# Float32r causal masks, and row sums of the diagonal quads on TensorE, in an attention kernel

## The diff under test

The masks, the identity used with them and the zeros become float32r (made as float32, then copied). The row maxima are split into two float32r parts instead of three bf16 parts, and turned by float32 transposes instead of bf16 matmuls. BY_PE takes each diagonal quad and, from group 4 on, one full quad. The banks of pv and sums are cleared by a zero matmul where a group's first quad on that bank is diagonal. The row sums of a quad run directly ahead of its pv, no longer between its blocks, and the fold of a group runs directly behind the pv of the next quad. GpSimd adds no diagonal quads and forms accs once its last quad of the group is added.

```diff
@@ -90,24 +90,28 @@
-    K["identb"] = sb("identb", [P, P], BF16)
-    K["mask_q"] = sb("mask_q", [P, P], BF16)
-    K["mask_k"] = sb("mask_k", [P, P], BF16)
+    K["identr"] = sb("identr", [P, P], F32R)
+    K["mask_q"] = sb("mask_q", [P, P], F32R)
+    K["mask_k"] = sb("mask_k", [P, P], F32R)
...
-    K["zeros"] = sb("zeros", [P, G], BF16)
+    K["zeros"] = sb("zeros", [P, P], F32R)
...
+            for to, frm in ((K["identr"], K["ident"]), (K["mask_q"], upper), (K["mask_k"], lower),
+                            (K["zeros"], blank)):
+                own.step(pool.tensor_copy(to[:, :], frm[:, :]))
@@ -788,12 +794,12 @@
     RING = 6
     BANKS = 2
     MX_BANKS = 3
-    BY_PE = {0: (0,), 3: (2,), 4: (2,), 5: (2, 4), 6: (2, 4), 7: (2, 4, 6)}
+    BY_PE = {0: (0,), 1: (1,), 2: (2,), 3: (3,), 4: (2, 4), 5: (2, 5), 6: (3, 6), 7: (3, 7)}
     COPY_AT = 2
-    NEGATE_STEPS = 3
+    NEGATE_STEPS = 1
     FOLD_LAG = 2
     ROWS = 3 * HD
-    MROWS = 3
+    MROWS = 2
     LOADS = 7 * DMA
     LAST_HEAD_GROUPS = 4
 
@@ -806,6 +812,7 @@
     by_pool = [q not in BY_PE.get(g, ()) for g, q in quads]
     pooled_groups = [g for g in range(NG) if any(p for p, quad in zip(by_pool, quads) if quad[0] == g)]
     summed_groups = sorted(BY_PE)
+    last_pooled = {g: max(q for q in range(g) if q not in BY_PE[g]) for g in pooled_groups}
 
     def pool_quads(n):
 
@@ -842,7 +849,7 @@
     for n in range(2 * QUADS):
         if ended(n):
             at = n + 2
-            while folded(at) or at in rows_at:
+            while folded(at) or folded(at + 1) or at in rows_at:
                 at += 1
             rows_at[at] = ended(n)
     assert max(rows_at) < 2 * QUADS
@@ -860,8 +867,7 @@
         pt = [sb(f"p{b}", [P, TPG, G], F32) for b in range(RING)]
         pmax = [sb(f"pmax{b}", [P, TPG, NG], F32) for b in range(2)]
         gmax = [sb(f"gmax{b}", [P, TPG], F32) for b in range(2)]
-        rest = sb("rest", [P, TPG], F32)
-        nm = [sb(f"nm{b}", [P, TPG, MROWS], BF16) for b in range(2)]
+        nm = [sb(f"nm{b}", [P, TPG, MROWS], F32R) for b in range(2)]
         acc = [sb(f"acc{b}", [P, 2, G], F32) for b in range(2)]
         accs = [sb(f"accs{b}", [P, G], F32) for b in range(2)]
         ot = [sb(f"ot{b}", [P, G], F32) for b in range(2)]
@@ -954,7 +960,7 @@
                 last = pe.matmul(mx[c % MX_BANKS][:, 0:w], qst[b][0:ROWS, q], kst[b][0:ROWS, kc * G:kc * G + w],
                                  start=True, stop=not diag)
                 if diag:
-                    last = pe.matmul(mx[c % MX_BANKS][:, w - P:w], K["identb"][:, :], K["mask_q"][:, :],
+                    last = pe.matmul(mx[c % MX_BANKS][:, w - P:w], K["identr"][:, :], K["mask_q"][:, :],
                                      start=False, stop=True)
                 last.then_inc(mx_ready, 1)
 
@@ -962,8 +968,8 @@
 
                 pe.wait_ge(nm_ready, gg + 1)
                 for t in range(TPG):
-                    last = pe.matmul(misc[0:MROWS, t * P:(t + 1) * P], nm[g % 2][:, t, :], K["identb"][:, :],
-                                     start=True, stop=True)
+                    last = pe.transpose(misc[0:MROWS, t * P:(t + 1) * P], nm[g % 2][:, t, :].bitcast(F32),
+                                        K["ident"][:, :])
                 last.then_inc(nmt_ready, 1)
 
             def scores(m, r, b, quad, j, gg):
@@ -977,29 +983,39 @@
                 last = pe.matmul(bank[:, w], kst[b][0:ROWS + MROWS, kb * P:(kb + 1) * P],
                                  qst[b][0:ROWS + MROWS, g * G + w.start:(g + 1) * G], start=True, stop=not diag)
                 if diag:
-                    last = pe.matmul(bank[:, w.start:w.start + P], K["identb"][:, :], K["mask_k"][:, :],
+                    last = pe.matmul(bank[:, w.start:w.start + P], K["identr"][:, :], K["mask_k"][:, :],
                                      start=False, stop=True)
                 last.then_inc(st_ready, 1)
 
+            def clear(bank):
+
+                pe.matmul(bank[:, :], K["zeros"][:, :], K["zeros"][:, :].unsqueeze(1).to_broadcast([P, TPG, P]),
+                          start=True, stop=False, skip_group_check=True)
+
+            def clear_banks(i, n, b, quad, gg):
+
+                g, q = quad
+                if q == g and q == BY_PE[g][0]:
+                    pe.wait_ge(sums_copied, nth(summed_groups, i, b, g) + 1)
+                    clear(sums)
+                if q == g and q == 0:
+                    pe.wait_ge(o_copied, gg + 1)
+                    clear(pv)
+
             def per_quadrant(bank, r, quad, weights, first):
 
                 g, q = quad
-                if first and g == 0:
-
-                    pe.matmul(bank[:, :], K["zeros"][:, 0:P], K["zeros"][:, :], start=True, stop=False,
-                              skip_group_check=True)
                 for j in range(TPG):
                     w = width(quad, j)
                     last = pe.matmul(bank[j * HD:(j + 1) * HD, w], weights(j), pt[r % RING][:, j, w],
-                                     start=(first and g > 0), stop=(q == g), skip_group_check=True)
+                                     start=(first and q < g), stop=(q == g), skip_group_check=True)
                 return last
 
             def add_exps(i, n, r, b, quad):
 
                 g, q = quad
                 pe.wait_ge(p_ready, TPG * (n + 1))
-                if q == BY_PE[g][0]:
-
+                if q == BY_PE[g][0] and q < g:
                     pe.wait_ge(sums_copied, nth(summed_groups, i, b, g) + 1)
                 last = per_quadrant(sums, r, quad, lambda j: K["ones_hd"][:, :], q == BY_PE[g][0])
                 if q == BY_PE[g][-1]:
@@ -1009,7 +1025,7 @@
 
                 g, q = quad
                 pe.wait_ge(p_ready, TPG * (n + 1))
-                if q == 0:
+                if q == 0 and g > 0:
                     pe.wait_ge(o_copied, gg + 1)
                 last = per_quadrant(pv, r, quad, lambda j: vh[b][:, TPG * q + j, :], q == 0)
                 last.then_inc(pv_done, 1)
@@ -1079,21 +1095,23 @@
                         if c == 0:
                             pe.wait_ge(qkv_loaded[h % 2], LOADS * (i + 1 + h // 2))
                         max_chunk(2 * MAXES * i + p, h % 2, c)
+                        if j == TPG - 1:
+                            clear_banks(i, n, b, quad, gg)
                         if j == TPG - 1 and n in rows_at:
                             h, g = rows_at[n]
                             misc_free()
                             last_misc = ("rows", group0 + h * NG + g)
                             turn_maxima(last_misc[1], g)
-                        if j == 1 and not by_pool[n % QUADS]:
-                            add_exps(i, quad0 + n, n, b, quad)
-                        if j == 0 and folded(n):
-                            h, g = folded(n)
-                            misc_free()
-                            last_misc = ("fold", group0 + h * NG + g)
-                            fold_group(i, h, last_misc[1], g)
                         if j == TPG - 1 and folded(n):
                             turn_group(last_misc[1])
+                    if not by_pool[n % QUADS]:
+                        add_exps(i, quad0 + n, n, b, quad)
                     values(quad0 + n, n, b, quad, gg)
+                    if folded(n + 1):
+                        h, g = folded(n + 1)
+                        misc_free()
+                        last_misc = ("fold", group0 + h * NG + g)
+                        fold_group(i, h, last_misc[1], g)
                 misc_free()
                 last_misc = ("fold", group0 + 2 * NG - 1)
                 fold_group(i, 1, last_misc[1], NG - 1)
@@ -1238,7 +1256,7 @@
 
             def adds(quad):
                 g, q = quad
-                return 4 if q == g else 1 if q == 0 else 2
+                return 1 if q == 0 else 2
 
             def negate(own, gg, g):
 
@@ -1248,10 +1266,8 @@
                     pool.wait_ge(nmt_ready, gg - 1)
                 pool.sem_inc(pool_gate, 1)
                 own.step(pool.tensor_copy(parts[:, :, 0], m[:, :]))
-                own.step(pool.tensor_tensor(rest[:, :], m[:, :], parts[:, :, 0], ALU.subtract))
-                pool.sem_inc(pool_gate, 1)
-                own.step(pool.tensor_copy(parts[:, :, 1], rest[:, :]))
-                pool.tensor_tensor(parts[:, :, 2], rest[:, :], parts[:, :, 1], ALU.subtract).then_inc(nm_ready, 1)
+                pool.tensor_tensor(parts[:, :, 1], m[:, :], parts[:, :, 0].bitcast(F32),
+                                   ALU.subtract).then_inc(nm_ready, 1)
 
             own = Own(pool, pool_step)
             for g in range(LAST_HEAD_GROUPS):
@@ -1269,13 +1285,7 @@
                     gg = group0 + b * NG + g
                     e, a = pt[n % RING], acc[g % 2]
                     if by_pool[n % QUADS]:
-                        if q == g:
-
-                            for j in range(TPG):
-                                pool.wait_ge(p_ready, TPG * (quad0 + n) + j + 1)
```

(28 more changed lines are left out.)

## What the kernel has to compute

```python
q = q * cos + _rotate_half(q) * sin
k = k * cos + _rotate_half(k) * sin
scores = jnp.einsum('bhqd,bhkd->bhqk', q, k) / norm
causal = jnp.tril(jnp.ones((S, S), dtype=bool))[None, None]
scores = jnp.where(causal, scores, jnp.finfo(scores.dtype).min)
attn = jax.nn.softmax(scores, axis=-1)
out = jnp.einsum('bhqk,bhkd->bhqd', attn, v)
```

## Where the time went without the edit

| | |
|---|---|
| time, median of 3 runs (us) | 3709.22 (3709.18 to 3710.91) |
| profiled execution: time, span (us) | 3712.33, 3710.3 |
| mean granted TensorE clock, share of full | 0.961 |
| TensorE matmuls busy (us, share of the span) | 3369.2 (91%) |
| TensorE weight loads busy | 1918.1 (52%) |
| VectorE busy | 2339.2 (63%) |
| GpSimd busy | 2220.2 (60%) |
| ScalarE busy | 1794.7 (48%) |

### Profiler output for the unedited kernel

The page is one execution under the profiler, slowest core; times in us unless marked ns, Lnnn a source line. Parts: engine busy times, 40 slices in busy tenths (PEclk is TensorE's granted clock), DMA queues, the critical chain, the costliest instruction groups (busy, mean ns, idle before and its releaser), DMA issues.

```text
span 3710.3 us, 68032 instructions
## 1 busy us (share of the span) xinstructions
PE 3369.2 (91%) x19569; PEld 1918.1 (52%) x19569; DVE 2339.2 (63%) x4058; ACT 1794.7 (48%) x3487; POOL 2220.2 (60%) x1917
## 2 busy tenths in 40 slices
PE   4767669999999799999999999999999999999998
PEld 3555548888888544444444444444444444444444
DVE  6888853333333376766766767767666676676776
ACT  3444433333333155555555555555555555555555
POOL 3454532222222177867768768777786776876877
PEclk9888879999999799999999999999999999999999
DMA  4747473111111502020120220202202112022020
GB/s 173 231 161 231 164 258 110 46 45 45 45 45 45 125 1 52 1 53 22 32 53 1 52 53 1 52 2 53 52 1 53 32 22 53 1 52 53 1 52 7
DMA packets 245959, 235.19 MB, mean 63 GB/s; under 512 B 203680, under 2 KB 203680, under 8 KB 234528
## 3 DMA queue, kind: packets, MB, share of 16 engines
q1 hardware_dynamic: 245600, 230.98, 22.5%
HBM read 142.87 MB, written 88.08 MB: 62 GB/s over the span
## 4 chain that ended last, share of the span: by engine, by line
PE 45%; POOL 12%; issue 4%; ACT 3%; DVE 1%; POOLq 1%; DMA 0%; ACTq 0%; DVEq 0%; SPq 0%
PE st L977 15%; PE pv L993 12%; POOL acc L1237 9%; PE mx L954 9%; PE sums L993 4%; ACT p L1120 2%; PE misc L1030 2%; POOL accs L1290 2%; PE misc L1038 1%; PE st L980 1%; PE mx L957 1%; DVE pmax L1166 1%; PE misc L965 0%; DMA vh<-v_heads 0%; POOL rest L1251 0%
## 5 line engine op out<-in xcount | busy, mean ns | idle before, releaser
L1166 DVE TENSOR_REDUCE pmax<-mx 128x1 f32<-128x512 f32 (+3 forms) x2352 | 1424.1, 641 | 714.4 <-PE mx L954 572.1
L1120 ACT ACTIVATE p<-st 128x512 f32<-128x512 f32 (+3 forms) x2308 | 1195.1, 563 | 1044.0 <-PE st L977 777.1
L1237 POOL TENSOR_TENSOR acc<-acc,p 128x1024 f32<-128x1024 f32 (+2 forms) x832 | 1301.2, 1564 | 132.8 <-POOL acc L1237 102.3
L977 PE MATMUL st<-qst,kst 99*128 99x512 f32 (+3 forms) x2308 | 1022.4, 444 | 58.9 <-issue 26.1
L954 PE MATMUL mx<-kst,qst 96*128 96x512 f32 (+3 forms) x2352 | 938.5, 404 | 26.7 <-DMA vh<-v_heads 23.6
L977 PEld LDWEIGHTS st<-qst,kst 99*128 99x128 f32 x2308 | 437.6, 190 | 910.5 <-ACT p L1120 769.7
L993 PE MATMUL pv<-p,vh 128*32 128x512 f32 (+3 forms) x4608 | 619.7, 568 | 0.0
L954 PEld LDWEIGHTS mx<-kst,qst 96*128 96x128 f32 x2352 | 460.8, 196 | 63.2 <-issue 24.6
L669 PE MATMUL gu<-m_x_hi,wt 128*128 128x512 f32 x1024 | 399.8, 390 | 24.5 <-DMA wt<-w_ternary 24.5
L670 PE MATMUL gu<-m_x_lo,wt 128*128 128x512 f32 x1024 | 399.5, 390 | 0.0
L1237 POOL TENSOR_TENSOR acc<-p 128x1024 f32<-128x1024 f32 x112 | 265.9, 2375 | 147.4 <-ACT p L1120 142.4
(11 more groups left out here) (123 smaller groups left out, 3762.4 us busy)
## 6 DMA issues: line engine op xcount, KB each, us to landing
qst<-qk_split SPq DMA_DIRECT2D x51, 512.0 KB, 7.9
kst<-qk_split SPq DMA_DIRECT2D x51, 512.0 KB, 13.2
qk_split<-e_hi SPq DMA_DIRECT2D x64, 256.0 KB, 2.0
qk_split<-e_lo SPq DMA_DIRECT2D x64, 256.0 KB, 2.2
wq<-w_mlp SPq DMA_DIRECT2D x9, 1536.0 KB, 9.5
w_ternary<-wqo SPq DMA_DIRECT2D x8, 1536.0 KB, 6.5
wt<-w_ternary SPq DMA_DIRECT2D x7, 1536.0 KB, 22.1
xg<-x SPq DMA_DIRECT2D x9, 1024.0 KB, 12.2
```

The source lines that it names most:

```text
L977: last = pe.matmul(bank[:, w], kst[b][0:ROWS + MROWS, kb * P:(kb + 1) * P], qst[b][0:ROWS + MROWS, g * G + w.start:(g + 1) * G], start=Tru ...
L1120: act.activation(pt[r % RING][:, j, w], st[(TPG * r + j) % BANKS][:, w], ACT.Exp, scale=SCALE).then_inc(p_ready, 1)
L1166: dve.reduce_max(pmax[g % 2][:, t, kc:kc + 1], mx[c % MX_BANKS][:, 0:w], axis=AX.X).then_inc(mx_read, 1)
L1237: own.step(pool.tensor_tensor(out, a, b, ALU.add))
```

## Timing with the edit

The edit cost 1.7% of the run time.

The changed kernel takes 3772.47 us (median of 4 runs) against 3710.06 us for the kernel before on the same chip: a ratio of 1.0166, with a 95% interval of 1.0153 to 1.0178.

A forecast was written before the change was run, and what follows sets the result against it. TensorE was taken to set the pace in the attention stage, so its gains and losses per head were summed times 16: 52 - 51 - 35 - 13 + 8 + 6 + 12 = -21 us, giving 3690 us, range 3635 to 3750.

The forecast's parts named there:

- about even, and off the path: GpSimd's adds of exps: it loses seven diagonal quads and gains five full ones per head, forecast to cost TensorE nothing.
- Masks in float32r save 51 us: TensorE's mask matmuls: 1,024 masks at 0.05 us less each in float32r, 51 us less, if the weight load hides.
- the 0.07 that I put down to the change of type: Matmul behind a bf16 mask: 0.31 us instead of 0.24, extra time that float32r masks were to avoid.
- the strongest one to the slow side: Float32r weight load behind a 128-column mask stays exposed, masks give nothing, added row sums remain: 3740 us; slower overall 0.34.
- The wait of a group's fold for accs: TensorE's 34.8 us wait at the fold goes, as GpSimd ends its sums before the diagonal quad: 35 us less.
- The turn of the maxima: Float32 turn of the row maxima on TensorE: 6 us more, an estimate.
- Row sums, 52 us: TensorE's passes: 12 per head at 0.99 us beside pv instead of 10 at 0.86, over 16 heads: 52 us more.
- clears, 12 us: Three more bank clears per head on TensorE, 48 x 0.24: 12 us more.
- The fold and the third products: Fold behind pv saves perhaps 0.1 us x 128 = 13; two more groups with a third product cost 8 us.

## Review

### Why the prediction was wrong

I forecast a small gain, 3690 us; the kernel became 62 us slower. The loss has two parts of like size. The row sums and clears that TensorE took over cost about 40 us; that cost was forecast, but the float32r masks, which were to pay for most of it, saved nothing. The other part is a wait that the sum did not hold at all. **VectorE's short add of the attention result into y comes up behind GpSimd's adds of the exps and stands until they end**, up to 2.46 us for an add that can take 0.29; TensorE then waits for the row maxima. With this add left out the changed kernel is 41 us faster (62.4 to 21.3 us above the kernel before), the kernel before only 4.2 us, and the kernel before with the new number formats 7.7 us. So 33 to 37 of the 62 us come with this add.

How long the add is held hangs on which GpSimd add it meets, and so on the sharing of quads: with the old sharing put back into the changed kernel the longest falls from 2.46 to 0.85 us. What TensorE loses by it hangs on what it has to do in the meantime: with the row sums back between a quad's blocks the add in quad (2, 2) was held just as long, and TensorE's stall of about 1.2 us there was gone. I had priced GpSimd's part as "about even, and off the path", by its busy time alone. Its time is about even, but where its 2.4 us adds fall in time is not, and the forecast looked only at TensorE.

The steps of the sum, one by one:

- Masks in float32r save 51 us: wrong, they save nothing, and in size this is the largest error of the sum. From a mask to the block behind the next one takes 0.36 us in bf16 and 0.35 in float32r; most of the 0.07 that I put down to the change of type stays in float32r. I had named this way myself as the strongest one to the slow side, with 3740 us, and given it too little. Without VectorE's add the changed kernel took 3733.0 us, near that figure, in part by luck, since the turn below was mis-sized as well; the wait behind GpSimd is what carried the time beyond the range's upper end of 3750. What holds the block behind a narrow matmul (the load of its weights, as I had guessed, or something else) was not tried by itself.
- The wait of a group's fold for accs, GpSimd's row sums, 35 us: about right in size, but it has two cures in this change. With the new formats alone it goes already (34.8 to 4.0 us), since GpSimd splits the maxima in fewer steps. The fold's new place behind a pv asks for accs earlier: with old sharing, new formats and new places the wait is back at 34.4 us, and with the new sharing it is 7.8.
- The turn of the maxima, 6 us: too low by far, and no row stood behind it. Four float32 transposes take 0.25 us more than four bf16 matmuls of three columns each, 128 times: 32 us, which eats the whole gain of the formats (3707.2 us with the formats alone, 4.6 less than before).
- Row sums, 52 us, and clears, 12 us: about right. Two passes more per head (a pass is TensorE's row sums of one quad) at 0.99 us and three clears at 0.24 were 43 us of this; the times of the quads show 40, at 0.81 to 0.89 us a pass. The other 21 us were for the move of the ten old passes from between the blocks to beside the pv, 0.13 each; with the passes put back between the blocks most gained about 0.1 us.
- The fold and the third products, -13 + 8 us: not measured alone.

The account: the formats -4.6 us, the new order and sharing without VectorE's add 33.6 us, that add 33.4 us more than with the formats alone (41.1 less 7.7): 62.4 us. In the second term passes and clears are 40 us by the quads; the rest, about -6 us, is what fold and places bring together, by difference only. Each difference of runs is uncertain by some 6 us.

### What to carry to other kernels

Before GpSimd's work is changed, look for short VectorE operations with two SBUF operands that something waits for, and ask which GpSimd instruction can be running when they come; a busy share of 57% says nothing about it. A wait that a change is meant to remove may have several cures in the same diff: put each in alone, since here the cheap one (fewer GpSimd steps) was enough as long as the fold stood in its old place. Another number format at a mask or a turn is worth only what the starts of the blocks behind it gain.

### What the runs showed of the hardware

- A VectorE add with both operands in SBUF that comes up while a GpSimd add runs is held until that one ends: in the changed kernel all 80 such adds ended 0.15 to 0.16 us after the GpSimd add, and one that came 0.08 us after the start of a 2.39 us add took 2.45 us; the other 48 took 0.29. The multiplication of the same size that reads one operand from PSUM took 0.291 to 0.293 us all 128 times, 72 of them begun while a GpSimd add of the exps ran. The Trainium skill, "SBUF — State Buffer", section "Who interferes with whom", says that a VectorE instruction with two SBUF inputs contends with a GpSimd instruction that reads SBUF, and one with at most one such input, outside the two-port modes, does not; these traces agree with both. The same section of the Trainium skill says that PE never waits on anyone; the trace does not contradict this for ports, but TensorE waited all the same, through the semaphores of the maxima.
- The one that comes first goes first: with bf16 masks VectorE's add in quad (2, 2) started 0.12 to 0.15 us ahead of a GpSimd add in every second head and took 0.29 us there, and that GpSimd add took 2.39 to 2.42 us, where 2.38 is the median. A shift of 0.2 to 0.3 us thus took a stall of 1.17 us away in 8 of 16 heads, 9 us in all.
- Four float32 transposes of 128 columns with two rows of output took 0.52 us, about 0.13 each; a float32r matmul of 128 columns in the masks took 0.06 us to the next start.
